# Expert tiles write their answers to token order from ids in their rows, and are transposed two tiles ahead

### What does this kernel compute?

```python
    xn = _layernorm(x, axis=-1)
    s = _L0_attn_ref(xn, ...)
    g = _silu(_L0_ffn_ref(xn, ...))
    x = x + s * g
    # in _L0_ffn_ref:
    expert_values, expert_indices = jax.lax.top_k(router_probs, k=TOP_K)
    expert_values = expert_values / (jnp.sum(expert_values, axis=-1, keepdims=True) + 1e-09)
    h = jax.nn.gelu(jnp.einsum('bsd,edi->bsei', x, ew1) + eb1)
    all_outputs = jnp.einsum('bsei,eid->bsed', h, ew2) + eb2
    moe_out = jnp.einsum('bse,bsed->bsd', weights_E, all_outputs)
    return x + _mlp(x, sh_w1, sh_b1, sh_w2, sh_b2) + moe_out
    # in _L2_ffn_ref (gated experts):
    act = h0 * jax.nn.silu(h1)
```

### What was edited?

The row in a slot becomes 130 wide: beside the 128 features it carries the row number of its token in a table of answers (two rows for a token, one for each choice) and a mark of the token's first expert. The routing stage makes both. In the expert stage VectorE works out from them, for each tile, the destinations of its 256 answers (padding slots get rows of their own), and GpSimd writes each half of `y` there by an indirect transfer, from three buffers in place of two; SyncE no longer stores `y`. The gathers become one plain load for each sequence of 512 tokens on SyncE's queue, and the ring of these buffers in the shared stage goes from two to four. Apart from that, rows are turned two tiles ahead, in three buffers of `xT`. Left out below: the changed indices of `rows`, the wider rows passed to the scatters of tokens, and `qT` of layer 0, which moves to another buffer.

```diff
 ROWS = 256
 HALVES = ROWS // P
 SLOT_FILLS = 3
+Y_DEEP = 3
+ROW = P + 2
...
-def gather(k, pool, b, top, dst):
-
-
-    for t in range(TPS):
-        for j in range(top):
-            at = k.slot[:, j, b * TPS + t:b * TPS + t + 1]
-            k.nc.gpsimd.indirect_dma_start(out=dst(j, t), out_offset=None, in_=k.answers,
-                                           in_offset=bass.IndirectOffsetOnAxis(at, 0)).then_inc(k.got[b], 16)
-    k.n_got[b] += 16 * top * TPS
+def gather(k, sp, b, top, dst):
+
+
+    rows = k.answers[k.n_sorted * k.LAYER_ROWS - 2 * k.NT * P:k.n_sorted * k.LAYER_ROWS, :].rearrange("(t p j) d -> p t j d", p=P, j=2)
+    sp.dma_start(dst, rows[:, b * TPS:(b + 1) * TPS, 0:top, :]).then_inc(k.got[b], 16)
+    k.n_got[b] += 16
...
+            @block.sync
+            def _(sp):
                 for b in range(NB):
                     if top == 2:
                         if b >= RING:
-                            pool.wait_ge(summed, b - RING + 1)
-                        gather(k, pool, b, 2, lambda j, t: rows[:, b % RING, j, t, :])
+                            sp.wait_ge(summed, b - RING + 1)
+                        gather(k, sp, b, 2, rows[:, b % RING])
                     else:
-                        gather(k, pool, b, 1, lambda j, t: k.g[:, b * TPS + t, :])
+                        gather(k, sp, b, 1, tiles(k.g, b).unsqueeze(2))
...
+                           allow_small_or_imprecise_dtypes=True).then_inc(made, 1)
+            nc.gpsimd.iota(rows[:, :, P], pattern=[[2 * P, T]], base=layer * k.LAYER_ROWS + k.most * ROWS, channel_multiplier=2,
                            allow_small_or_imprecise_dtypes=True).then_inc(made, 1)
...
                 link(V.tensor_reduce(tie[:], eq[:], AX.X, ALU.max))
+                if j == 0:
+                    link(V.tensor_copy(rows[:, :, P + 1], tie[:]))
                 link(V.tensor_tensor(hot[j][:], eq[:], over(tie), ALU.is_equal))
...
-            link(V.tensor_copy(k.owner[:, 0:n_tiles], passed[:]))
+            link(V.tensor_copy(k.owner[:, 0:n_tiles], passed[0:1, :]))
+            link(V.tensor_scalar(k.host[:, 0:n_tiles], passed[:], -1.0, float(E), ALU.mult, ALU.add))
...
-    DEEP, ROW_DEEP = 4, 6
+    width, most = packed.shape[2], k.most
+    DEEP, ROW_DEEP, AT_DEEP, AHEAD = 4, 6, 8, 2
...
-        xs, xT = st.sb("xs", [P, ROW_DEEP, HALVES, P]), st.sb("xT", [P, 2, ROWS])
+        xs, xT = st.sb("xs", [P, ROW_DEEP, HALVES, ROW]), st.sb("xT", [P, AHEAD + 1, ROWS])
...
-        y = st.sb("y", [P, 2, HALVES, P])
+        y = st.sb("y", [P, Y_DEEP, HALVES, P])
+        own, at = st.sb("own", [P, most, HALVES]), st.sb("at", [P, AT_DEEP, HALVES], I32)
+        named = st.sb("named", [P, AT_DEEP, HALVES])
...
                     sp.wait_ge(turned, i - ROW_DEEP + 1)
+                    sp.wait_ge(named_s, i - ROW_DEEP + 1)
                 rows = k.slots[i * ROWS:(i + 1) * ROWS, :].rearrange("(h p) d -> p h d", p=P)
                 sp.dma_start(xs[:, i % ROW_DEEP], rows).then_inc(x_in[i % ROW_DEEP], 16)
...
                 if i + DEEP < n_tiles:
                     load_weights(i + DEEP)
-                sp.wait_ge(read, i + 1)
-                rows = k.answers[i * ROWS:(i + 1) * ROWS, :].rearrange("(h p) d -> p h d", p=P)
-                sp.dma_start(rows, y[:, i % 2]).then_inc(y_out[i % 2], 16)
-            for j in range(2):
-                sp.wait_ge(y_out[j], 16 * ((n_tiles - j + 1) // 2))
+
+        @block.gpsimd
+        def _(pool):
+            def spread(i):
+                pool.wait_ge(placed, i + 1)
+                pool.wait_ge(read, i + 1)
+                for h in range(HALVES):
+                    nc.gpsimd.indirect_dma_start(out=k.answers, out_offset=bass.IndirectOffsetOnAxis(at[:, i % AT_DEEP, h:h + 1], 0),
+                                                 in_=y[:, i % Y_DEEP, h, :], in_offset=None).then_inc(y_out[i % Y_DEEP], 16)
+
+            nc.gpsimd.iota(own[:], pattern=[[ROWS, most], [P, HALVES]], base=layer * k.LAYER_ROWS, channel_multiplier=1,
+                           allow_small_or_imprecise_dtypes=True).then_inc(own_made, 1)
+            for i in range(n_tiles):
+                spread(i)
+            for j in range(Y_DEEP):
+                k.n_y_out[j] += 32 * ((n_tiles - j + Y_DEEP - 1) // Y_DEEP)
+                pool.wait_ge(y_out[j], k.n_y_out[j])
...
@@ -703,7 +725,7 @@
                 pe.wait_ge(x_in[i % ROW_DEEP], 16 * (i // ROW_DEEP + 1))
                 if i >= 2:
                     pe.wait_ge(moved, i - 1)
-                turn(nc, turn_ps[i % 2], [xs[:, i % ROW_DEEP, h, :] for h in range(HALVES)], k.ident).then_inc(turned, 1)
+                turn(nc, turn_ps[i % 2], [xs[:, i % ROW_DEEP, h, 0:P] for h in range(HALVES)], k.ident).then_inc(turned, 1)
...
-            turn_rows(0)
+            for i in range(AHEAD):
+                turn_rows(i)
             for n in range(LAST + 1):
                 up_chunk(n)
-                if n % chunks == 1 and n // chunks + 1 < n_tiles:
-                    turn_rows(n // chunks + 1)
+                if n % chunks == 1 and n // chunks + AHEAD < n_tiles:
+                    turn_rows(n // chunks + AHEAD)
...
         def _(dve):
             def move_rows(i):
                 dve.wait_ge(turned, i + 1)
-                if i >= 2:
-                    dve.wait_ge(up, (i - 1) * chunks)
-                nc.vector.tensor_copy(xT[:, i % 2, :], turn_ps[i % 2][:, 0:ROWS]).then_inc(moved, 1)
+                if i > AHEAD:
+                    dve.wait_ge(up, (i - AHEAD) * chunks)
+                nc.vector.tensor_copy(xT[:, i % (AHEAD + 1), :], turn_ps[i % 2][:, 0:ROWS]).then_inc(moved, 1)
 
             def answer(i):
                 dve.wait_ge(down, (i + 1) * chunks)
-                if i >= 2:
-                    dve.wait_ge(y_out[i % 2], 16 * (i // 2))
+                if i >= Y_DEEP:
+                    dve.wait_ge(y_out[i % Y_DEEP], y_base[i % Y_DEEP] + 32 * (i // Y_DEEP))
                 b2 = w[:, i % DEEP, biases + sides * chunks:width]
-                nc.vector.tensor_tensor(y[:, i % 2], down_ps[i % 2][:, 0:ROWS].rearrange("p (h d) -> p h d", d=P),
+                nc.vector.tensor_tensor(y[:, i % Y_DEEP], down_ps[i % 2][:, 0:ROWS].rearrange("p (h d) -> p h d", d=P),
                                         b2.unsqueeze(1).to_broadcast([P, HALVES, P]), ALU.add).then_inc(read, 1)
 
-            move_rows(0)
+            def name_rows(i):
+                dve.wait_ge(x_in[i % ROW_DEEP], 16 * (i // ROW_DEEP + 1))
+                marks = xs[:, i % ROW_DEEP]
+                nc.vector.scalar_tensor_tensor(named[:, i % AT_DEEP], marks[:, :, P + 1], k.host[:, i:i + 1], marks[:, :, P],
+                                               ALU.not_equal, ALU.add).then_inc(named_s, 1)
+
+            def place_rows(i):
+                if i == 0:
+                    dve.wait_ge(own_made, 1)
+                if i >= AT_DEEP:
+                    dve.wait_ge(y_out[(i - AT_DEEP) % Y_DEEP], y_base[(i - AT_DEEP) % Y_DEEP] + 32 * ((i - AT_DEEP) // Y_DEEP + 1))
+                dve.wait_ge(named_s, i + 1)
+                nc.vector.tensor_tensor(at[:, i % AT_DEEP], named[:, i % AT_DEEP], own[:, i], ALU.max).then_inc(placed, 1)
+
+            for i in range(AHEAD):
+                move_rows(i)
+                name_rows(i)
...
             for n in range(LAST + 1):
                 i, c = n // chunks, n % chunks
+                if c == 0:
+                    place_rows(i)
...
-                if c == 1 and i + 1 < n_tiles:
-                    move_rows(i + 1)
+                if c == 1 and i + AHEAD < n_tiles:
+                    move_rows(i + AHEAD)
+                    name_rows(i + AHEAD)
                 if c == 1 and i >= 1:
                     answer(i - 1)
...
-    RING = 2
+    RING = 4
...
-        arrived = [n + 32 * TPS for n in k.n_got]
-
-        @block.gpsimd
-        def _(pool):
+        arrived = [n + 16 for n in k.n_got]
+
+        @block.sync
+        def _(sp):
             for b in range(NB):
                 if b >= RING:
-                    pool.wait_ge(summed, b - RING + 1)
-                gather(k, pool, b, 2, lambda j, t: rows[:, b % RING, j, t, :])
+                    sp.wait_ge(summed, b - RING + 1)
+                gather(k, sp, b, 2, rows[:, b % RING])
...
-        most = slot_tiles(k.NT * P, 2)
+        k.most = most = slot_tiles(k.NT * P, 2)
+        k.LAYER_ROWS, k.n_sorted = most * ROWS + 2 * k.NT * P, 0
...
-        k.slots = nc.dram_tensor("slots", (most * ROWS, P), F32, kind="Internal").ap()
-        k.answers = nc.dram_tensor("answers", (most * ROWS, P), F32, kind="Internal").ap()
+        k.owner, k.host = sb("owner", [1, most], I32), sb("host", [P, most])
+        k.slots = nc.dram_tensor("slots", (most * ROWS, ROW), F32, kind="Internal").ap()
+        k.answers = nc.dram_tensor("answers", (3 * k.LAYER_ROWS, P), F32, kind="Internal").ap()
...
```

(91 more changed lines are left out.)

### What did one profiled run look like?

How to read it: one execution, slowest core, us unless ns; L and a number is a source line. 1 busy time by engine, 2 the same in 40 slices (tenths; PEclk the granted TensorE clock), 3 DMA queues, 4 the chain that set the end, 5 groups by cost and what they waited for, 6 DMA issues and landing times. The chain is left out here.

```text
span 2659.8 us, 41153 instructions
## 1 busy us (share of the span) xinstructions
PE 2059.2 (77%) x14039; PEld 1326.2 (50%) x14039; DVE 1473.7 (55%) x3920; ACT 1163.6 (44%) x2345; POOL 395.5 (15%) x474
## 2 busy tenths in 40 slices
PE   3536996369139999999999999995771179989976
PEld 3325984249135555555555555553661034444445
DVE  5684222532347677767767767763443455666524
ACT  1223542245103666666666666661220104555552
POOL 0360017050412510000000000000004510000000
PEclk9867998579659999999999999997996556898888
DMA  3414641066132100000000000003551122313001
GB/s 117 137 42 140 231 145 52 1 197 226 40 116 44 37 11 1 1 1 1 1 1 1 1 1 1 1 1 98 186 182 51 47 96 70 102 61 100 20 10 32
DMA packets 133972, 173.15 MB, mean 65 GB/s; under 512 B 16728, under 2 KB 93632, under 8 KB 133328
## 3 DMA queue, kind: packets, MB, share of 16 engines
q1 hardware_dynamic: 123104, 144.52, 16.9%
q0 software_dynamic: 10240, 20.99, 2.6%
q10 hardware_dynamic: 432, 5.11, 0.5%
HBM read 68.06 MB, written 45.15 MB: 43 GB/s over the span
## 5 line engine op out<-in xcount | busy, mean ns | idle before, releaser
L1844 ACT ACTIVATE t_p<-t_p,t_low 128x512 f32<-128x512 f32 x512 | 369.3, 721 | 333.2 <-DVE t_low L1915 333.1
L1915 DVE CUSTOM_DVE_ANT_0 t_p<-bank,L2t_skewed 128x512 f32<-128x512 f32 x512 | 332.6, 687 | 277.1 <-PE bank L1737 277.1
L127 PE MATMUL pair<-ident,t_p 128*128 128x128 f32 x2048 | 279.8, 280 | 0.0
L127 PEld LDWEIGHTS pair<-ident,t_p 128*128 128x128 f32 x2048 | 218.9, 141 | 94.7 <-issue 92.5
L2244 ACT ACTIVATE alibi_p<-pair 128x1024 f32<-128x1024 f32 (+1 forms) x192 | 168.9, 884 | 173.3 <-PE pair L2131 173.2
L2303 DVE CUSTOM_DVE_ANT_0 alibi_junk<-bank,alibi_later 128x512 bf16<-128x512 f32 (+1 forms) x256 | 150.7, 622 | 101.6 <-PE bank L2143 99.0
L1995 POOL COPY t_wide<-t_inverse 128x512 f32<-128x512 f32 x64 | 39.4, 616 | 863.9 <-DVE t_inverse L1931 855.1
L2143 PE MATMUL bank<-alibi_k_aug,alibi_q_aug 32*128 32x512 f32 (+1 forms) x256 | 106.4, 573 | 36.0 <-DMA alibi_k_aug<-aug_k 16.0
L1737 PE MATMUL bank<-t_k_hi,t_q_hi 64*128 64x512 f32 x512 | 128.2, 497 | 3.5 <-DVE t_low L1915 3.2
L1737 PEld LDWEIGHTS bank<-t_k_hi,t_q_hi 64*128 64x128 f32 x512 | 47.7, 183 | 161.6 <-issue 149.6
L1759 PE MATMUL pair<-t_pT,t_v 128*64 128x512 f32 x512 | 123.8, 605 | 1.5 <-DVE t_hT L1938 1.5
(11 more groups left out here) (476 smaller groups left out, 4335.8 us busy)
## 6 DMA issues: line engine op xcount, KB each, us to landing
L0moe_w<-L_packed SPq DMA_DIRECT2D x39, 578.0 KB, 3.2
L2moe_w<-L_packed SPq DMA_DIRECT2D x39, 450.0 KB, 2.9
L1moe_w<-L_packed SPq DMA_DIRECT2D x23, 578.0 KB, 3.3
alibi_q_aug<-aug_q SPq DMA_DIRECT2D x8, 1024.0 KB, 7.4
alibi_k_aug<-aug_k SPq DMA_DIRECT2D x8, 1024.0 KB, 7.5
L2t_skewed<-bias_table SPq DMA_DIRECT2D x16, 448.0 KB, 9.3
slots<-g ACTq DMA_DIRECT2D x3, 1664.0 KB, 10.2
L0moe_xs<-slots SPq DMA_DIRECT2D x39, 128.0 KB, 3.0
```

The source lines that it names most:

```text
L127: last = nc.tensor.transpose(out[0:piece.shape[1], j * P:j * P + piece.shape[0]], piece, ident[0:piece.shape[0], 0:piece.shape[0]])
L1844: nc.scalar.activation(p[:, u % RING, :], p[:, u % RING, :], ACT.Exp, bias=low[:, u % 16:u % 16 + 1], scale=-1.0, accum_out=sums[:, n % 2, ...
L1915: nc.vector.tensor_tensor_reduce(out=p[:, u % RING, :], in0=score_ps[h][:], in1=skewed[:, (n % PAIRS) * 2 + h, start:start + SEQ], scale=- ...
```

### How long did it take before?

| what | before |
|---|---|
| time, median of 3 runs | 2652.27 us (2650.13 to 2656.62) |
| profiled execution: time, span | 2661.59 us, 2659.8 us |
| TensorE busy | 2059.2 us (77%) |
| VectorE busy | 1473.7 us (55%) |
| ScalarE busy | 1163.6 us (44%) |
| GpSimd busy | 395.5 us (15%) |
| mean granted TensorE clock | 0.869 of full speed |

### Faster or slower?

The kernel now needs 4.3% less time.

| | before | after |
|---|---|---|
| time, median of all runs | 2662.23 us (2650.13 to 2670.43, 10 runs) | 2546.88 us (2539.57 to 2555.22, 9 runs) |
| ratio to before | | 0.9572, 95% interval 0.9548 to 0.9596 |
| span of the profiled execution | 2659.8 us | 2541.0 us |

What follows compares the result with a forecast made beforehand. GpSimd's gather lists were taken to pace three stages, and a wait for turned rows to slow the layer 2 experts. 113 us removed and 11 added gave 2652 - 102 = 2550 us, range 2526 to 2595.

Steps and rivals of the forecast that it cites:

- The pace of the stages without lists: Layer 0 shared stage, layer 2 and 3 norms: computing engine sets the pace, 63, 27, 42 us, so 22, 18, 47 less.
- The turn two tiles ahead: Layer 2 experts: TensorE's 29.6 us wait is for VectorE's copy of turned rows; turning earlier removes an estimated 26 us.
- No gain in layers 0 and 1: Expert stages of layers 0 and 1 gain nothing, as TensorE is busy there for 141.3 of 144.0 us.
- The scatter pairs hide behind the tiles: Expert stages: a GpSimd scatter pair needs about 2.7 us, below tiles of 3.7 us, about 3.1 in layer 2.
- The way in which the kernel would have become slower: Pairs taking 5 us pace all 101 expert tiles, costing about 120 us, ending near 2690 us; slower given 0.04.
- The ends of the stages: Expert stages: the last scatter pair ends about 3 us later than the store did, three times.
- The routing: Three routing stages: making the marks costs VectorE some 2 us.
- the sum of 102 us: Whole kernel: 113 us removed, 11 added, taking 2652 us to 2550 us.

### Why was the prediction right in its course and off in two of its terms?

The main cause of the gain is that GpSimd no longer paces three stages. Before, it gathered answers by lists of 128 rows, 1.25 us each, one behind the other, and the layer 0 shared stage, the layer 2 norm and the layer 3 norm took 85.0, 45.1 and 89.5 us; with plain loads they take 61.9, 22.9 and 38.6 us, 96.2 us less together. What the deeper ring of the shared stage adds to that was not run apart. With rows turned one tile ahead as before and only the new writing of answers, that gain was whole and the kernel took 0.977 of its time. The second cause is the earlier turn (TensorE turns the rows two tiles ahead and not one): the layer 2 experts went from 144.3 to 105.7 us, 38.6 less, and with the earlier turn alone they took 109.3 us and the kernel 0.988 of its time. Against these stand three ends of stages that got longer, by 24.9 us together.

- **The pace of the stages without lists.** The forecast took the busy time of the engine that is left to compute (TensorE in the shared stage, VectorE in the norms) and added 4 to 8 us: 63, 27 and 42 us, 87 us less in all. They came out at 61.9, 22.9 and 38.6 us. Right, and 9 us too careful.
- **The turn two tiles ahead.** The forecast took the 29.6 us that TensorE was seen to wait in the layer 2 experts for a wait behind VectorE's copy of the turned rows, and put the worth of the earlier turn at 26 us. The cause was right: the profile's row names no cause for the wait, but with all else of the change and the turn one tile ahead TensorE waited 29.4 us there again, and with the earlier turn alone that wait was gone. The size was not right: 38.6 us. TensorE's busy time for the same matmuls also fell, from 114.8 to 105.1 us (667 of its 672 records), at a granted clock of 1.00 both times. The trace shows where: in a chain each matmul's record overlaps the one before it by 0.16 us, and the first one behind the wait overlaps none and lasts 0.45 us instead of 0.38. That is 0.23 us more busy time a tile, some 9 us in all. The wait recorded ahead of a matmul was thus only three quarters of what it cost. The whole can be read from the period of the tiles: before, a tile came every 3.87 us, now every 2.84, and 1.03 us times 39 tiles is 40 us.
- **No gain in layers 0 and 1.** Right: 141.0 and 81.3 us became 140.8 and 81.0. TensorE was busy for 141.9 of 144.0 us in layer 0 and for 80.5 of 81.0 in layer 1, and with the turn one tile ahead the stages took 141.0 and 81.2 us.
- **The scatter pairs hide behind the tiles.** A pair is the two lists by which GpSimd writes the answers of a tile. Right: a list took 0.96 us and a pair about 2.5 with the issue, below the 2.84 us in which a tile of layer 2 comes, and TensorE was busy for 105.05 of 105.7 us. The way in which the kernel would have become slower, 5 us for a pair, did not occur, although transfers were busy for 0.72 of that stage.
- **The ends of the stages.** The forecast gave them 3 us each, the time of the last pair. They grew by 8.9, 5.7 and 10.3 us. This step failed because it ended a stage with the last pair and left out what follows it: GpSimd then drains, and the next stage starts only behind that, 6.42 us after 78 lists and 3.80 us after 46, where the drain took 0.03 us before. Without the drains the ends grew by 2.5, 1.9 and 3.9 us, near the 3 us forecast. With drains put between the tiles the last one took 1.19 us after 14 lists, and the ends shrank by 11.7 us. In the kernel before the same price was paid where it hardly showed, since VectorE's last sums ran beside the drain of the gathers: in the shared stage the drain ended 1.4 us after the last sum, in the norms 2.2 and 3.3 us ahead of the square root.
- **The routing.** For the marks that the three routing stages add to the rows the forecast was 2 us in all. The stretches that hold them changed by +0.9, +1.9 and -1.2 us. The size fits, but it is too small to be told from other differences there.

The Trainium skill, Perfetto Trace Analysis, section "DMA Instruction — SWDGE (GPSIMD)", says that the profile's record of such a list ends when its descriptors are written and not when its data has moved. This trace agrees: the last list of layer 0 is recorded up to 383.36 us, and transfers still run in the window from 384 to 385. The Trainium skill, DMA: Bandwidth & Descriptors, section "Anatomy of one DMA — SWDGE (gpsimd) path", prices one such transfer at a fixed 2.0 us or so plus its bytes, an estimate of 2.15 us for a list of 64 KB. The gathers of the shared stage before landed 2.5 us after their issue (median), which agrees within 0.4 us. The drain comes on top.

The two large errors were of opposite sign: the turn gave 12.6 us more than forecast, the ends took 15.9 us more, and the gathers gave 9 us more. That the sum of 102 us came out near the measured 114 is in part luck. About 8 us of the difference between the two profiled executions are a stretch in the last layer that ran at another granted clock and that the change does not touch: the same instructions took between 527 and 551 us in five executions.

### What carries over to other kernels?

Moving a data-dependent address from the reading side to the writing side pays where the reader waits for the lists with nothing else to do and the writer has a slack engine and a longer period: here 96 us of lists were traded for 25 us at the ends of stages. Read the worth of a wait in a pipelined stage from the period of its tiles, not from the wait alone. Look at the ends of stages as well: here GpSimd drained behind its lists before the next block could start, and that took longer the more lists it had issued.

### What did the runs show of the hardware that was not expected?

GpSimd's drain at the end of a block costs 82 to 85 ns for each indirect list that it issued since its last drain, even when all of them have landed: 14 lists 1.19 us, 32 lists 2.67, 46 lists 3.80, 64 lists 5.28, 78 lists 6.42. All lists here have 128 rows, so whether the price goes by lists or by rows stays open. Drains put after every eighth tile reset the count. They took 3.93 to 5.10 us each, and the expert stages kept their length, as GpSimd had idle time there (it was busy for 70.97 of the 105.70 us in layer 2). In layer 2 they put the last list 1.2 us later.
